# A bias moved from the first layer's matmuls into the second layer's relu

### What is the reference?

```python
def _sage_conv(x, src, dst, Wl, bl, Wr):
    msg_sum = jax.ops.segment_sum(x[src], dst, num_segments=N_NODES)
    deg = jax.ops.segment_sum(jnp.ones_like(src, dtype=x.dtype), dst, num_segments=N_NODES)
    mean = msg_sum / jnp.maximum(deg, 1.0)[:, None]
    return mean @ Wl.T + bl + x @ Wr.T
h = _sage_conv(x, src, dst, W1l, b1l, W1r)
h = jax.nn.relu(h)
h = _sage_conv(h, src, dst, W2l, b2l, W2r)
...
x = _layernorm(x + _L0_gnn_ref(...), axis=-1)
x = _layernorm(x + _L1_gnn_ref(...), axis=-1)   # three more layers, 128 -> 256 -> 256 -> 128
```

### What was edited?

Pass a1 issues no bias product; the first node product of each half opens the PSUM bank instead. Its rows are stored without the bias. Pass a2 gets that bias as one value per partition (features lie on partitions after the transposition) and hands it as an operand to the two activations that take the relu, for nodes and for edges. One small load brings the column, behind those of the weights.

```diff
@@ -394,6 +394,8 @@
         cv["bias"] = pr.sb(pr.ctx, f"{n}_bias", [P, fo])
         cv["r32"] = pr.sb(pr.ctx, f"{n}_r32", [P, kt, fo])
         cv["bias_row"] = pr.sb(pr.ctx, f"{n}_bias_row", [P, T, P], F32R)
+        if "owed" in cv:
+            cv["owed_col"] = pr.sb(pr.ctx, f"{n}_owed", [P, 1])
     with ExitStack() as c:
         raws = pr.sb(c, "w_raw", [P, len(convs), 2, 512])
         brows = pr.sb(c, "b_row", [2, len(convs), 256])
@@ -405,6 +407,7 @@
         pbias = pr.ps(c, "pbias")
         s_in = [pr.counter(f"w_loaded{i}", 16) for i in range(len(convs))]
         s_pe, s_out, s_mid = pr.counter("w_turned"), pr.counter("w_done"), pr.counter("w_mid")
+        s_owed = pr.counter("w_owed", 16)
         block = c.enter_context(nc.Block())
 
         @block.sync
@@ -420,6 +423,10 @@
                         sp.dma_start(to, cv[key].rearrange("(k p) n -> p k n", p=P)).then_inc(s_in[i].sem, 16)
                 for n in range(2):
                     sp.dma_start(brow[n:n + 1, 0:fo], cv["b"].rearrange("(a n) -> a n", a=1)).then_inc(s_in[i].sem, 16)
+            for cv in convs:
+                if "owed" in cv:
+                    sp.dma_start(cv["owed_col"][:, :], cv["owed"].rearrange("(p a) -> p a", a=1)).then_inc(s_owed.sem, 16)
+                    sp.wait_ge(s_owed.sem, 16)
 
         @block.tensor
         def _(pe):
@@ -570,6 +577,8 @@
     D = cv.get("ahead", PHASES)
     shared = cv.get("shared", 0)
     biased = cv.get("biased", False)
+    bare = cv.get("bare", False)
+    owed = cv.get("owed_col")
     R = 3 if flat is not None else 2
     FUNC = ACT.Relu if cv["relu"] else ACT.Copy
     late = 2 if norm else 1
@@ -774,7 +783,7 @@
                         pe.matmul(product[s][:, :], pr.two_rows[:, :],
                                   cv["bias_row"][:, :, :].rearrange("p a n -> p (a n)"),
                                   start=True, stop=False, skip_group_check=True)
-                if split:
+                if split and not bare:
                     pe.matmul(halves(s)[:, 2 * u:2 * u + 2, 0, :], pr.two_rows[:, :], cv["bias_row"][:, 0:2, :],
                               start=True, stop=False, skip_group_check=True)
                 for t in range(2 * u, 2 * u + 2):
@@ -782,7 +791,7 @@
                     both = product[s][:, t * C * fo:(t + 1) * C * fo]
                     for k in range(kt):
                         pe.matmul(to, t_full[:, r, k, t * P:(t + 1) * P], cv["r32"][:, k, :],
-                                  start=(not split and (biased or not norm) and t == 0 and k == 0), stop=False,
+                                  start=(k == 0 and (t == 2 * u if split else t == 0) and (bare or biased or (not split and not norm))), stop=False,
                                   skip_group_check=True)
                     for w in range(2):
                         n = 2 * t + w
@@ -828,8 +837,11 @@
             def edges_full(p):
                 wait(act, s_eturned, p.n(1))
                 wait(act, s_eproduct, p.n(-1))
-                act.activation(e_full[:, p.slot(2), :, :].rearrange("p k n -> p (k n)"), e_turned[:, 0:kt * 2 * P],
-                               FUNC).then_inc(s_efull.sem, 1)
+                to, frm = e_full[:, p.slot(2), :, :].rearrange("p k n -> p (k n)"), e_turned[:, 0:kt * 2 * P]
+                if owed is not None:
+                    act.activation(to, frm, FUNC, bias=owed[:, :]).then_inc(s_efull.sem, 1)
+                else:
+                    act.activation(to, frm, FUNC).then_inc(s_efull.sem, 1)
 
             def nodes_full(g):
                 s = g.slot(2)
@@ -837,7 +849,11 @@
                     wait(act, s_turned, g.n(0, kt) + (k + 1))
                     if k == 0:
                         wait(act, s_product, g.n(-1))
-                    act.activation(t_full[:, s, k, :], turned[(s * kt + k) % 2][:, :], FUNC).then_inc(s_full.sem, 1)
+                    bank = turned[(s * kt + k) % 2]
+                    if owed is not None:
+                        act.activation(t_full[:, s, k, :], bank[:, :], FUNC, bias=owed[:, :]).then_inc(s_full.sem, 1)
+                    else:
+                        act.activation(t_full[:, s, k, :], bank[:, :], FUNC).then_inc(s_full.sem, 1)
 
             def to_ring(p):
                 wait(act, s_eproduct, p.n(1))
@@ -1767,9 +1783,9 @@
     with ExitStack() as ctx:
         pr = Program(nc, ctx, N, src.shape[0])
         convs = [
-            dict(name="a1", h=x, out=h1, relu=False, w=1, f_out=128, turned=True, flat=x_flat, split=True, Wl=a_wl1, Wr=a_wr1, b=a_b1),
+            dict(name="a1", h=x, out=h1, relu=False, w=1, f_out=128, turned=True, flat=x_flat, split=True, bare=True, Wl=a_wl1, Wr=a_wr1, b=a_b1),
             dict(name="a2", h=h1, out=o1, relu=True, w=1, f_out=128, turned=True, Wl=a_wl2, Wr=a_wr2, b=a_b2,
-                 res=x),
+                 owed=a_b1, res=x),
             dict(name="b1", h=x1, out=g1, relu=False, w=1, f_out=256, turned=False, Wl=b_wl1, Wr=b_wr1, b=b_b1),
             dict(name="b2", h=g1, out=g2, relu=True, w=2, f_out=256, turned=False, Wl=b_wl2, Wr=b_wr2, b=b_b2),
             dict(name="b3", h=g2, out=o2, relu=True, w=2, f_out=128, turned=False, biased=True, Wl=b_wl3, Wr=b_wr3, b=b_b3,
```

### What did one profiled run look like?

One profiled execution on the slowest core, in us unless ns is written; L12 is line 12 of the kernel. 1 busy time (PEld: TensorE's weight loads), 2 busy tenths in 40 slices (PEclk: granted clock), 3 DMA queues, 4 the chain that ended last, 5 costly groups with the idle time before them and its releaser, 6 DMA issues. The chain is left out here.

```text
span 5170.6 us, 156513 instructions
## 1 busy us (share of the span) xinstructions
PE 4929.6 (95%) x42202; PEld 4870.4 (94%) x42203; DVE 3702.7 (72%) x10002; ACT 2552.4 (49%) x7254; POOL 2596.3 (50%) x3143
## 2 busy tenths in 40 slices
PE   1899989999998999999899999999999899999999
PEld 0788889999998999999899999999999899999999
DVE  4688877888887999999666666676676455555555
ACT  0455547777774333333333333333332566666666
POOL 1788866666654444444322322322221766666664
PEclk9999999999998999999999999999999999999999
DMA  1677777888875656666555555555554677777776
GB/s 30 171 209 211 210 204 202 229 228 229 229 226 159 198 193 197 195 196 195 166 176 180 173 176 179 173 176 178 173 177 163 210 229 226 226 229 225 228 227 192
DMA packets 1247579, 1007.08 MB, mean 195 GB/s; under 512 B 70406, under 2 KB 1178275, under 8 KB 1247492
## 3 DMA queue, kind: packets, MB, share of 16 engines
q1 hardware_dynamic: 1171780, 825.23, 51.9%
q0 software_dynamic: 75712, 180.76, 11.5%
HBM read 645.58 MB, written 360.13 MB: 195 GB/s over the span
## 5 line engine op out<-in xcount | busy, mean ns | idle before, releaser
L1222 PE MATMUL f_product_b<-f_ring_b,f_onehot_b 128*128 x6272 | 997.1, 281 | 0.0
L1222 PEld LDWEIGHTS f_product_b<-f_ring_b,f_onehot_b 128*128 128x128 f32 x6272 | 856.2, 189 | 0.0
L789 PE MATMUL m_product_a<-m_ring_a,m_onehot_a 128*128 x4704 | 846.7, 290 | 0.0
L1278 ACT ACTIVATE f_ring_b<-f_e_product_b,t_rec_all 128x256 f32 (+1 forms) x784 | 328.9, 471 | 1010.1 <-PE f_e_product_b L1235 1010.1
L1216 PE MATMUL f_product_b<-b_r_all,f_t_hi_b 128*128 128x256 f32 x2352 | 723.1, 307 | 0.0
L1155 POOL TENSOR_TENSOR f_held_b<-ones_all 1x1 f32<-1x1 f32 x390 | 71.4, 183 | 1243.7 <-ACT f_e_idx_b L1260 1153.6
L1218 PE MATMUL f_product_b<-b_r_all,f_t_lo_b 128*128 128x256 f32 x2352 | 661.2, 281 | 0.0
L1217 PE MATMUL f_product_b<-b_r_all,f_t_hi_b 128*128 128x256 f32 x2352 | 659.6, 280 | 0.0
L789 PEld LDWEIGHTS m_product_a<-m_ring_a,m_onehot_a 128*128 128x128 f32 x4704 | 651.7, 192 | 0.0
L912 DVE TENSOR_TENSOR m_onehot_b<-iota_all,t_win_all 128x512 f32<-128x512 f32 x392 | 276.6, 706 | 500.8 <-PE m_product_b L789 500.8
L912 DVE TENSOR_TENSOR m_onehot_a<-iota_all,t_win_all 128x512 fp32r<-128x512 f32 (+1 forms) x784 | 537.2, 686 | 102.3 <-PE m_product_a L789 94.1
(11 more groups left out here) (196 smaller groups left out, 12402.0 us busy)
## 6 DMA issues: line engine op xcount, KB each, us to landing
g<-f_rows_out_b SPq DMA_DIRECT2D x392, 512.0 KB
f_rows_in_b<-g SPq DMA_DIRECT2D x196, 512.0 KB, 4.1
m_rows_in_b<-g SPq DMA_DIRECT2D x196, 512.0 KB
m_t_full_a<-in_x_flat_dram SPq DMA_DIRECT2D x196, 256.0 KB
h<-m_rows_out_a SPq DMA_DIRECT2D x196, 256.0 KB
m_rows_in_a<-h SPq DMA_DIRECT2D x196, 256.0 KB
m_res_in_a<-in_x_dram SPq DMA_DIRECT2D x196, 256.0 KB, 3.1
x<-m_rows_out_a SPq DMA_DIRECT2D x196, 256.0 KB
```

What stands on the lines that cost most here:

```text
L789: mm = pe.matmul(both, onehot[:, s, n, :], ring[:, bass.ds(at[n] * (C * fo), C * fo)], start=False, stop=(w == 1), skip_group_check=True)
L1222: mm = pe.matmul(to, onehot[:, s, n, :], ring[:, bass.ds(at[n] * (2 * fo) + half * fo, fo)], start=False, stop=(w == 1 and half == 1))
```

### What were the times without the change?

| what | value |
|---|---|
| median of 3 runs | 5173.94 us |
| profiled execution, own time | 5172.29 us |
| its span | 5170.6 us |
| TensorE matmul, busy | 4929.6 us (95%), 42202 instructions |
| VectorE, busy | 3702.7 us (72%) |
| ScalarE, busy | 2552.4 us (49%) |
| GpSimd, busy | 2596.3 us (50%) |
| bias product of a1 (L778) | 392 records, median 365 ns, 156.9 to 763.8 us |
| bias product of a2 (L774) | 196 records, median 478 ns, 791.9 to 1571.3 us |

### What was predicted before the run?

TensorE was taken to bound the first layer, GpSimd next. Removing 392 bias products at about 0.10 us each saves some 38 us, less 2 us for GpSimd and the rows' store: 5138 us, range 5130 to 5157 us.

### Did it help?

The edit hardly moved the run time (-0.48%).

The kernel after takes 5149.7 us (median of 8 runs, 5147.28 to 5153.2), against 5174.45 us before (8 runs on the same chips). The ratio is 0.9952, 95% interval 0.9942 to 0.9963: 25 us less, where 36 were forecast. The profiled execution took 5149.41 us.

The account below looks back on a forecast made before the run.

Parts of the forecast that it names:

- TensorE limits the first layer: First layer's pass: TensorE is the limit, with 257 us of matmul in a stretch of 270 us.
- the idle time before the bias product: TensorE's remaining idle time, before a group's first bias product: put down to issue, read as register loads of ring places.
- this idle time stays as it is: First layer, TensorE: the register loads of the ring places, read as the cause of its idle time, stay.
- 0.10 us a product from the timeline: First layer, TensorE: each bias product priced by start-to-start distance, about 0.10 us; 0.20 us a group, some 38 us.
- GpSimd's gathers come next, at 2.87 us a group: First layer: GpSimd is the next limit at 2.87 us a group, just under the 2.90 us TensorE would need.
- the store takes some of it: First layer: a shorter group leaves the rows' store less time; 2 us taken off for this and GpSimd together.
- the 8.8 us of the forecast: First layer: VectorE's wait for the rows' store in the profiled stretch of the kernel before.
- the second layer absorbs the bias in its relus: Second layer: ScalarE stands idle 0.83 us a group, so a relu that takes 0.1 us more would be absorbed.
- the slower side: Second layer: bias relus some 0.6 us longer each, costing 78 us, ending near 5214 us; chance of over 0.2% slower 0.03.
- The load of the bias column: Small load for the second layer's bias: falls under VectorE's work on the weights.

### Why the prediction held in direction and was off in size

**The main cause.** The time fell because 392 bias products (matmuls that only put the bias into PSUM) left TensorE's stream in the first layer: 0.228 us a group of 512 nodes, 0.114 each. Only 0.108 us a group reached the time (3.092 to 2.984 us, 21 us over the pass; 0.13 us in its middle), because the pace there is set by TensorE's sequencer, which feeds the engine. Once a group it loads eight ring places (they tell which of the edge results kept in SBUF the group's nodes add) into registers (0.99 us before, 0.92 after), and nothing new reaches TensorE until the load and 0.38 us of register and wait operations are done. Queued matmuls hide part of it. Without the bias products 0.68 us are queued when the load starts, not 0.85, and the distance between the groups grew from 0.52 to 0.62 us. From a group's first weight load to the start of the register load the sequencer took 1.755 us before and 1.694 after, so its round lost 0.06 us there and 0.065 us in the load, where TensorE lost 0.228 us of work. That the sequencer sets the pace was shown by leaving the register load out, with most address operations: the kernel before then took 5108.4 in place of 5170.5 us, 2.745 us a group, with TensorE busy for 270.00 of 270 us. The shares of the load and of the address operations were not separated, and why the load became shorter is open.

**That TensorE limits the first layer: right, but by its sequencer.** I read the idle time before the bias product as the register load of the ring places. That was right, as the run without that load shows.

**That this idle time stays as it is: the step that failed.** It was treated as a constant beside the matmuls, when it is a difference, load plus followers less queued work. The work that goes is also the work that hid it. This cost 0.10 us a group, some 19 us over 196 groups. The forecast took 0.10 us a product from the timeline, some 38 us in all; that was itself 15% low (0.114 each by the mean, 45 us). By luck the two errors partly cancel: 25 us came where 36 were forecast.

**That GpSimd's gathers come next, at 2.87 us a group: not at work here.** With one gather a group in place of two, GpSimd waited 1.2 us a group, and the kernel took 5137.7 in place of 5149.7 us, 5 of these 12 us ahead of the first group. The sum itself was good: the gathers do take over once the register load is gone. The changed kernel without it ran at 2.885 us a group, TensorE waited for gathered rows, and with one gather in place of two the time fell from 5129.7 to 5092.5 us.

**That the store takes some of it: no.** From 200 to 720 us VectorE waited 5.0 us for stores before and 3.0 us after (the 8.8 us of the forecast are those up to 740 us).

**That the second layer absorbs the bias in its relus: right.** Each activation took 0.094 us more, far from the 0.6 us of the slower side, and the layer 778.7 us against 778.2. The load of the bias column does not show; the first layer started no later.

**The rivals that fell.** The ring write that holds back the next projection: a second PSUM bank for it left both kernels where they were (5148.7 and 5172.1 us), 23.4 us apart. With the register load and half of the gathers left out of both, and a second bank in the one without bias products, taking the products out was worth 38 us (5097.9 to 5059.6 us), 7 of them ahead of the first group, and 0.17 us a group. With one bank it was worth 5.4 us. So the products are worth near what they cost on TensorE only where nothing else is next in line; here four limits lie within 0.45 us a group: register load, gathers, ring write and, as far as the trace tells, VectorE's one-hot matrices.

### What carries over to other kernels?

Where an engine's sequencer stops for a register load and the engine lives on its queue, what counts is load plus followers less queued work: removing matmuls also removes cover, so forecast less than their distance in the timeline (here about half of it came). Better still, add up the sequencer's own round, from one register load to the next: a change gains what it takes out of that round. Idle time put down to "issue" that returns once a group is worth a look at the sequencer's own rows before its size is taken as fixed. Fewer, longer loads were no remedy here, where each is covered only once: 16 values in place of two times 8 made the kernel 0.44% slower.

### What did the runs show of the hardware that was not expected?

- A register load of 8 values took from 0.60 to 1.14 us in the same pass, 0.92 us in the mean; with one gather a group 0.86 us. One of 16 values took 1.38 us. What its length depends on is open.
- A kernel with more work was faster: without the register load, the one with the bias products took 5108.4 us and the one without them 5129.7. GpSimd's one-element marker took 184 ns in the median of the first and 357 ns in the second.
- A bias operand of one value per partition adds 0.094 us to an activation out of PSUM, for 256 and for 512 columns alike.
